# Non-local stage: values as four 32-column tiles, part of the row sums added by GpSimd, weights laid out ahead

**Trace summary.** The page is one execution under the profiler, slowest core; times in us unless marked ns, Lnnn a source line. Parts: engine busy times, 40 slices in busy tenths (PEclk is TensorE's granted clock), DMA queues, the critical chain, the costliest instruction groups (busy, mean ns, idle before and its releaser), DMA issues. The chain is left out here.

```text
span 849.6 us, 15663 instructions; the slowest of 8 cores (835.6 to 849.6 us)
## 1 busy us (share of the span) xinstructions
PE 690.5 (81%) x6543; PEld 350.5 (41%) x6543; DVE 536.3 (63%) x875; ACT 336.5 (40%) x716; POOL 149.7 (18%) x69
## 2 busy tenths in 40 slices
PE   7999999999998887999774567688856868862587
PEld 3622332332334666766532443233334323322465
DVE  3535665566544777899928554865684685598324
ACT  3223444444444538566313334155424235602112
POOL 5000000000002002899800000130040040011200
PEclk8759999999999999999986877979999989986559
DMA  3200000000000000000000000000000000000001
GB/s 63 67 14 1 1 1 1 1 2 1 1 1 1 2 2 1 3 3 3 3 1 0 1 2 0 1 0 1 1 1 0 1 0 1 1 0 0 3 2 40
DMA packets 14936, 4.82 MB, mean 6 GB/s; under 512 B 13267, under 2 KB 14867, under 8 KB 14867
## 3 DMA queue, kind: packets, MB, share of 16 engines
q1 hardware_dynamic: 13981, 3.67, 2.0%
q10 hardware_dynamic: 886, 0.16, 0.1%
HBM read 3.02 MB, written 0.80 MB: 5 GB/s over the span
## 5 line engine op out<-in xcount | busy, mean ns | idle before, releaser
L358 DVE TENSOR_REDUCE nl_part<-nl_banks 112x1 f32<-112x448 f32 x196 | 112.7, 619 | 91.9 <-PE nl_banks L202 91.6
L329 ACT ACTIVATE nl_probs<-nl_banks 128x448 f32<-128x448 f32 (+1 forms) x175 | 86.2, 542 | 122.7 <-PE nl_banks L243 122.7
L202 PE MATMUL nl_banks<-nl_phi,nl_theta 32*112 32x448 f32 x392 | 103.7, 619 | 0.0
L234 PE MATMUL nl_banks<-nl_theta,nl_phi 32*128 32x448 f32 (+1 forms) x350 | 98.4, 615 | 0.0
L257 PE MATMUL nl_banks<-nl_probs,nl_g 128*33 128x448 f32 (+1 forms) x350 | 89.1, 570 | 0.0
L925 POOL TENSOR_TENSOR nodes<-tri_area,tri_v2s 128x1792 f32<-128x1792 f32 x20 | 79.7, 4022 | 16.3 <-ACT tri_area L763 9.5
L925 DVE TENSOR_TENSOR tri_area<-tri_area,tri_banks 128x1792 f32<-128x1792 f32 x36 | 71.1, 2014 | 3.4 <-ACT tri_banks L829 3.2
L1280 PE MATMUL gat_banks<-gat_gather,nodes 128*64 128x98 f32 (+1 forms) x448 | 47.5, 364 | 28.4 <-POOL nodes L1485 14.3
L1480 POOL TENSOR_TENSOR nodes<-tokens,gat_rows 128x896 f32<-128x896 f32 x8 | 16.7, 2083 | 257.1 <-DVE tokens L1562 257.1
L1292 PE MATMUL gat_banks<-gat_xg,gat_wqk 128*128 128x480 f32 (+2 forms) x80 | 44.4, 645 | 12.5 <-DVE gat_xg L1511 12.5
L1280 PEld LDWEIGHTS gat_banks<-gat_gather,nodes 128*64 128x64 f32 x448 | 29.3, 166 | 55.6 <-issue 27.7
(11 more groups left out here) (233 smaller groups left out, 1166.9 us busy)
## 6 DMA issues: line engine op xcount, KB each, us to landing
out_dram<-fft_Y SPq DMA_DIRECT2D x8, 98.0 KB
gat_wvp<-in_graph_wvp_dram SPq DMA_DIRECT2D x2, 192.0 KB
nl_x_in<-in_x_dram SPq DMA_DIRECT2D x1, 320.0 KB
nl_x_in<-in_x_dram SPq DMA_DIRECT2D x1, 304.0 KB
nl_x_in<-in_x_dram SPq DMA_DIRECT2D x2, 128.0 KB, 4.1
gat_wqk<-in_graph_wqk_dram SPq DMA_DIRECT2D x1, 256.0 KB
fft_tab<-in_dft_dram SPq DMA_DIRECT2D x1, 146.0 KB, 2.1
tri_wo<-in_L_conv_Wo_dram SPq DMA_DIRECT2D x8, 8.0 KB
```

What stands on the lines that cost most here:

```text
L202: mm = pe.matmul(bank[0:TT, 0:NQ], projected[THETA][r:r + D, q:q + TT], projected[PHI][r:r + D, kc * NQ:(kc + 1) * NQ], start=True, stop=True)
L234: pe.matmul(at_of(c, m), projected[PHI][r:r + D, m * P:m * P + KT[m]], projected[THETA][r:r + D, cols], start=True, stop=False)
L329: act.activation(probs[0:KT[m], i % 4, :], ps[0:KT[m], S_BANKS[i % 3], 0:NQ], ACT.Exp).then_inc(probs_ready, 1)
L358: dve.tensor_reduce(part[:, t, kc:kc + 1], ps[0:TT, BANK[n], 0:NQ], AX.X, ALU.max).then_inc(dve_out, 1)
```

**Old kernel.**

- time, median of 3 runs: 850.49 us (847.03 to 913.3)
- profiled execution: its time, and its span on the slowest core: 851.36 us, 849.6 us
- spans of the 8 cores: 835.6 to 849.6 us
- non-local stage on that core: about 0 to 266 us
- busy in 100 to 150 us: PE 50.00, VectorE 31.77, ScalarE 22.09, GpSimd 0.00 us
- granted clock of TensorE in stretches of 5 us: 1.00 from 20 to 30; 0.68 in 30 to 35; 0.50 from 35 to 65; 0.90 in 65 to 70; 1.00 after it
- G matmuls (50 instructions): 30.22 to 39.39 us
- maxima of chunk 0 made by VectorE: done at 33.84 us
- scores of chunk 0 begin; copy of its sums begins: 39.69 us; 87.95 us
- copy of the sums of chunk 5 begins; output matmuls (Y) of chunk 6 begin: 237.03 us; 264.60 us

**Computes.**

```python
def _L0_conv_ref(x, w_theta, b_theta, w_phi, b_phi, w_g, b_g, w_out, b_out):
    b, h, w, c = x.shape                      # 8, 56, 56, 64
    xf = x.reshape(b, h * w, c)
    theta = jnp.einsum('bnc,cd->bnd', xf, w_theta) + b_theta   # d = 32
    phi = jnp.einsum('bnc,cd->bnd', xf, w_phi) + b_phi
    g = jnp.einsum('bnc,cd->bnd', xf, w_g) + b_g
    f = jax.nn.softmax(jnp.einsum('bnd,bmd->bnm', theta, phi), axis=-1)
    y = jnp.einsum('bnm,bmd->bnd', f, g)
    out = jnp.einsum('bnd,do->bno', y, w_out) + b_out
    return x + out.reshape(b, h, w, -1)
x = _L0_conv_ref(...)
...
```

**Change tried.**

- The values matmul loses its column of ones. Four key tiles (a quad) go to the four 32-column groups of TensorE, in one bank; it is issued after every second pair.
- The row sums: GpSimd adds the exponentials of tiles 0 to 17 of each chunk into one tile (17 adds of 128 x 448 float32), and a new job Z sums that tile and tiles 18 to 24 with matmuls against ones (8 of them); ScalarE copies the result. GpSimd waits ahead of its 15th add until VectorE has made the next chunk's rows of maxima.
- Twelve buffers of exponentials in place of 4; four score banks in place of 3; one values bank in place of 2.
- Y takes two matmuls per 128 tokens in place of one.
- Two maxima jobs beside each pair (three beside the last two pairs of a chunk); 8 of those of chunk 1 are made before the first chunk. G goes in four parts between the early jobs, and there are 3 and 6 more matmuls on a tile of zeros: before the first projection, and before the first R.
- The weights come in three transfers from arrays laid out on the host, in place of ten.

```diff
-    G = 15
+    G_PARTS = [range(0, 7), range(7, 14), range(14, 20), range(20, NK)]
+    QUADS = (NK + 3) // 4
+    quad = lambda q: range(4 * q, min(4 * q + 4, NK))
+    ADDED = 18
+    RESTS = 15
+    PROBS = 12
     THETA, PHI = 0, 1
     early = [("T", 0), ("T", 1), ("P", (THETA, 0)), ("P", (PHI, 0))]
+    AHEAD = 2
     for c in range(1, QC):
         early += [("T", c + 1)] * (c + 1 < QC) + [("P", (PHI, c))] + [("A", (0, c - 1, t)) for t in range(PER)]
-    early += [("A", (0, QC - 1, t)) for t in range(PER)] + [("P", (THETA, 1)), ("G", 0), ("G", 1), ("R", 0)]
+        early += [("G", c // 2 - 1)] * (c % 2 == 0) + [("P", (THETA, 1))] * (c == 2)
+        early += [("A", (1, c - QC + AHEAD, t)) for t in range(PER)] * (c >= QC - AHEAD)
+    early += [("A", (0, QC - 1, t)) for t in range(PER)] + [("G", 3), ("R", 0)]
     beside = [[] for _ in range(UNITS + 1)]
+    ahead = [("A", (c, kc, t)) for c in range(1, QC) for kc in range(QC) for t in range(PER)][AHEAD * PER:]
+    for n in range(UNITS):
+        many = 3 if n % PAIRS >= PAIRS - 2 else 2
+        beside[n], ahead = ahead[:many], ahead[many:]
             beside[first + PAIRS - 2].append(("R", c + 1))
         if c + 2 < QC:
-            beside[first + PAIRS // 2].append(("P", (THETA, c + 2)))
-        beside[min(first + PAIRS + 2, UNITS)].append(("Y", c))
+            beside[first + 2].append(("P", (THETA, c + 2)))
+        beside[first + PAIRS].append(("Z", c))
+        beside[min(first + PAIRS + 3, UNITS)].append(("Y", c))
-    OWNER = {"T": "act", "P": "act", "G": "act", "A": "dve", "R": "act", "Y": "dve"}
-    S_BANKS, SIDE_BANKS = (0, 1, 2), (3, 4, 5)
-    BANK = [n % 8 if n < len(early) else SIDE_BANKS[(n - len(early)) % 3] for n in range(len(JOBS))]
-    GROUP = [m[2] % 4 if n < len(early) else 2 + m[2] % 2 if what == "A" else None for n, (what, m) in enumerate(JOBS) for m in [m if what == "A" else (0, 0, 0)]]
+    OWNER = {"T": "act", "P": "act", "G": "act", "A": "dve", "R": "act", "Z": "act", "Y": "dve"}
+    S_BANKS, SIDE_BANKS, Y_BANK = (0, 1, 2, 3), (4, 5, 7), 6
+    R_BANK = 5
+    BANK = [R_BANK if n == len(early) - 1 else n % 8 if n < len(early) else SIDE_BANKS[(n - len(early)) % 3] for n in range(len(JOBS))]
+    place = {job: n for jobs in beside for n, job in enumerate(jobs)}
+    GROUP = [None if what != "A" else m[2] % 4 if n < len(early) else (2, 3, 1)[place[what, m]] for n, (what, m) in enumerate(JOBS)]
...
-        w4 = [sb("w_theta4", [C + 1, 4, D]), sb("w_phi4", [C + 1, 4, D])]
-        wg, wo = sb("wg", [C + 1, A]), sb("wo", [64 + A, C + 1])
+        w8 = sb("w_both", [C + 1, 8, D])
         less, ones_b = sb("less", [LESS, N], BF16), sb("ones_b", [LESS, P], BF16)
-        g = sb("g", [P, NK, A])
-        probs = sb("probs", [P, 4, NQ])
+        probs, added, ones = sb("probs", [P, PROBS, NQ]), sb("added", [P, 2, NQ]), sb("ones", [P, D])
         warm = sb("warm", [P, 512], BF16)
-        y = sb("y", [64 + A, 2, PER * 2, ROW])
+        y, ysum = sb("y", [P, 2, PER * 2, ROW]), sb("ysum", [P, 2, PER * 2, ROW])
...
-        MADE = 3
-        WARMING = 10
+        WARMING, WARM_AT_P, WARM_AT_R = 10, 3, 6
...
                     if m == (THETA, 0):
-                        pe.wait_ge(w_in, 16 * 4)
+                        pe.wait_ge(w_in, 16)
...
                 if what == "G":
-                    tiles = range(G) if m == 0 else range(G, NK)
-                    pe.wait_ge(wg_in, 16 * 2)
-                    pe.wait_ge(made, MADE)
-                    pe.wait_ge(act_out, emptied(AT["T", QC - 1])[1])
+                    tiles = G_PARTS[m]
+                    pe.wait_ge(wg_in, 16)
+                    pe.wait_ge(act_out, emptied(AT["T", min(2 * m + 1, QC - 1)])[1])
                     for t in tiles:
-                        mm = pe.matmul(bank[0:KT[t], (t - tiles[0]) * A:(t - tiles[0] + 1) * A], xT[:, t * P:t * P + KT[t]], wg[:, :], start=True, stop=True)
+                        mm = pe.matmul(bank[0:KT[t], (t - tiles[0]) * D:(t - tiles[0] + 1) * D], xT[:, t * P:t * P + KT[t]], wg[:, :], start=True, stop=True)
...
                     pe.wait_ge(y_ready, m + 1)
+                    pe.wait_ge(act_out, emptied(AT["Z", m])[1])
                     for k in range(PER):
-                        mm = pe.matmul(bank[:, k * (C + 1):(k + 1) * (C + 1)], y[:, m % 2, 2 * k:2 * k + 2, :].rearrange("p r w -> p (r w)"), wo[:, :], start=True, stop=True)
+                        for w, of in enumerate((y, ysum)):
+                            mm = pe.matmul(bank[:, k * (C + 1):(k + 1) * (C + 1)], of[:, m % 2, 2 * k:2 * k + 2, :].rearrange("p r w -> p (r w)"), wo[:, w, :], start=(k + w == 0), stop=(k == PER - 1 and w == 1))
+                if what == "Z":
+                    pe.wait_ge(probs_ready, tile_of(m, NK - 1) + 1)
+                    pe.wait_ge(adds_done, adds_of(m, ADDED - 1))
+                    summed = [(P, added[:, m % 2, :])] + [(KT[t], probs[0:KT[t], tile_of(m, t) % PROBS, :]) for t in range(ADDED, NK)]
+                    for k, (rows, tile) in enumerate(summed):
+                        r = 32 * (k % 4)
+                        mm = pe.matmul(bank[r:r + D, 0:NQ], ones[0:rows, :], tile, start=(k < 4), stop=(k + 4 >= len(summed)))
                 mm.then_inc(side_mm, 1)
             def at_of(c, m):
-                return ps[0:KT[m], S_BANKS[tile_of(c, m) % 3], 0:NQ]
...
-                    if i < 3:
+                    if i < 4:
                         free(S_BANKS[i])
                     else:
-                        pe.wait_ge(probs_ready, i - 2)
+                        pe.wait_ge(probs_ready, i - 3)
...
-            def values(n):
-                c, u = n // PAIRS, n % PAIRS
-                pe.wait_ge(probs_ready, tile_of(c, pair(u)[-1]) + 1)
-                if n == 0:
-                    pe.wait_ge(act_out, emptied(AT["G", 1])[1])
-                if u == 0 and c < 2:
-                    free(6 + c)
-                if u == 0 and c >= 2:
-                    pe.wait_ge(y_ready, c - 1)
-                for m in pair(u):
-                    r = 64 * (m % 2)
-                    mm = pe.matmul(ps[r:r + A, 6 + c % 2, 0:NQ], g[0:KT[m], m, :], probs[0:KT[m], tile_of(c, m) % 4, :], start=(m < 2), stop=(m >= NK - 2))
+            def values(c, q):
+                tiles = quad(q)
+                pe.wait_ge(probs_ready, tile_of(c, tiles[-1]) + 1)
+                if (c, q) == (0, 0):
+                    pe.wait_ge(act_out, emptied(AT["G", len(G_PARTS) - 1])[1])
+                    free(Y_BANK)
+                if c and q == 0:
+                    pe.wait_ge(y_ready, c)
+                for k, m in enumerate(tiles):
+                    mm = pe.matmul(ps[32 * k:32 * k + D, Y_BANK, 0:NQ], g[0:KT[m], m, :], probs[0:KT[m], tile_of(c, m) % PROBS, :], start=(q == 0), stop=(m + 4 >= NK))
                 mm.then_inc(pv_done, 1)
+            def warming(count):
+                for n in range(count):
+                    pe.matmul(ps[:, Y_BANK, :], warm[:, 0:P], warm[:, :], start=True, stop=True)
             pe.wait_ge(warm_ready, 1)
-            for n in range(WARMING):
-                pe.matmul(ps[:, 7, :], warm[:, 0:P], warm[:, :], start=True, stop=True)
-            for n in range(len(early)):
+            warming(WARMING)
+            for n in range(2):
                 side_job(n)
-            pe.wait_ge(wo_in, 64)
+            warming(WARM_AT_P)
+            for n in range(2, len(early) - 1):
+                side_job(n)
             scores(0)
+            free(Y_BANK)
+            warming(WARM_AT_R)
+            side_job(len(early) - 1)
+            pe.wait_ge(wo_in, 16)
             less_maxima(0)
             at = len(early)
             for n in range(UNITS + 1):
@@ -272,34 +299,30 @@
                 at += len(jobs)
                 if n + 1 < UNITS:
                     scores(n + 1)
-                for j in jobs[:2]:
-                    side_job(j)
+                for j in jobs:
+                    if JOBS[j][0] == "A":
+                        side_job(j)
                 if n + 1 < UNITS:
                     less_maxima(n + 1)
-                if n < UNITS:
-                    values(n)
-                for j in jobs[2:]:
-                    side_job(j)
+                if n < UNITS and (n % PAIRS % 2 or n % PAIRS == PAIRS - 1):
+                    values(n // PAIRS, n % PAIRS // 2)
+                for j in jobs:
+                    if JOBS[j][0] != "A":
+                        side_job(j)
...
-            for t, w, v in ((w4[THETA], w_theta, b_theta), (w4[PHI], w_phi, b_phi)):
-                act.dma_start(t[0:C, :, :], w.unsqueeze(1).broadcast_to([C, 4, D])).then_inc(w_in, 16)
-                act.dma_start(t[C:C + 1, :, :], v.unsqueeze(0).unsqueeze(0).broadcast_to([1, 4, D])).then_inc(w_in, 16)
-            act.wait_ge(cleared, 2)
-            act.dma_start(wg[0:C, 0:D], w_g).then_inc(wg_in, 16)
-            act.dma_start(wg[C:C + 1, 0:D], b_g.unsqueeze(0)).then_inc(wg_in, 16)
```

(108 more changed lines are left out.)

3 lines of the change are left out of this document (added).

**Predicted.** The prediction took TensorE to bound the stage and summed 850.5 - 24 (seven chunks) - 15 (clock) + 1 (early part, net) = 812 us; it predicted 813 us, range 800 to 831 us.

**Effect.** New time over old: 0.990, so faster.

The changed kernel took 841.87 us (median) against 850.13 us before, a ratio of 0.990 with a 95% interval of 0.987 to 0.993: about 9 us faster, where 37 us had been forecast. One of the four runs of each kernel was slow (886.6 and 913.3 us) and is left out of the ratio. In the profiled executions the slowest core, core 3 in both, has a span of 839.1 us for 849.6.

What follows compares the result with a forecast made beforehand.

Steps and rivals of the forecast that it cites:

- the first term: In the chunks of this stage: net 3.4 us saved a chunk, 24 us for seven.
- TensorE bounds the chunk: In this stage TensorE is busy all the time from 40 to 262 us; VectorE, ScalarE and GpSimd have room.
- Quads save 5.3 us a chunk: Values on TensorE: issued 7 times a chunk in place of 13, removing 6 x 0.88 = 5.3 us.
- The new job Z, the row sums, costs 1.8 us: Row sums on TensorE, each chunk: about two steps like those of the values, 1.8 us added.
- The longer output job Y costs 0.6 us: Output job on TensorE, each chunk: its greater length adds some 0.6 us.
- Fewer collisions of maxima jobs with the odd last tile give back 0.5 us: At the last tile of each chunk on TensorE: fewer collisions of maxima jobs give back about 0.5 us.
- Pairs without values between them cost nothing in the sum: Double pairs in each chunk: no cost entered the sum, only a possible ScalarE stall of some 2 us at worst.
- a stall of up to 2 us, for ScalarE: In each chunk: pairs without values leave ScalarE hardly any slack, a stall of some 2 us at worst.
- A steady clock is worth some 15 us in the first chunk: First chunk, 35 to 66 us: spread G, earlier maxima jobs and matmuls on zeros keep the clock up, some 15 us.
- The weights' fewer transfers save 1 us, the longer early list costs 2: Early part of the stage: fewer weight transfers save perhaps 1 us, the longer early list costs 2 us.
- GpSimd keeps up: GpSimd's 17 additions at half of 2.08 us take 18 us in a chunk of 26 us, so it isn't the bound.

Runs made afterwards that it cites:

- five executions with the same early part: The changed kernel and four edits of it (values two tiles at a time, 128 rows in Z, half-column reductions, small GpSimd additions): 841.87, 862.35, 834.6, 831.79, 828.74 us.
- six variants: Six edits of the changed kernel: values by twos, 128-row Z, half-column reductions, small GpSimd additions, zeros in the input wait, G as one block; 828.74 to 862.35 us.

**Why the prediction was wrong.**

Forecast were 813 us, from 24 us saved in seven chunks, 15 us by a clock that stays up in the first, and 1 us lost, net, elsewhere. Measured were 842 us. The main cause is that the first term came to nothing: a chunk takes 30.34 us after the change and 30.37 us before it. TensorE is its bound, and what the values freed there went, on the same engine, to the new row sums, the longer output job and stalls between the remaining steps.

On the slowest core the forecast had some 17 us ahead of the copy of the first chunk's sums (the clock and one chunk's 3.4 us, less 1) and some 21 us in the six chunks behind it. Measured were 7.0 us ahead of it, a loss of 1.4 us from there to the stage's end, and 4.9 us gained in the later stages, 10.5 us in all.

- **TensorE bounds the chunk: right, but for waits on VectorE.** With the values issued two tiles at a time again, everything else as changed, the period rose to 33.52 us; with GpSimd's additions nearly taken away it fell only to 29.99 us. The other engines follow, except that TensorE waits for VectorE's reductions in places, as told below.
- **Quads save 5.3 us a chunk: right, before stalls.** Four tiles of keys on the four column groups (a quad) take 0.89 us, two of them 0.88 us, and seven steps stand where thirteen did. The Trainium skill has it so: "TensorE: Matmul & The Clock Gate", the table "Why this matters for your kernels", says that matmuls with few output columns run side by side when each has its own column group. The trace agrees, for tiles that all have 128 rows.
- **The new job Z, the row sums, costs 1.8 us: too small, it is 2.5 us.** Counted were two rounds of four matmuls. The last key tile has 64 rows, and its matmul ran alone for 0.87 us. Reading 128 rows in it instead brought Z to 1.64 us, the period to 29.48 us, and the stage end 5.6 us forward.
- **The longer output job Y costs 0.6 us: it is 0.9 us** (1.93 us for 1.04): it has eight matmuls for four, and they run one after another.
- **Fewer collisions of maxima jobs with the odd last tile give back 0.5 us: right by itself, and outweighed.** With three maxima jobs for four that step fell by 0.7 us (3.10 to 2.39). But the pair behind it also has a third one, on rows that its scores use, and takes 1.89 us for 1.14.
- **Pairs without values between them cost nothing in the sum: wrong, they cost 1.6 us.** Three times a chunk two pairs follow each other and take 3.09, 2.69 and 2.69 us where 2.28 had been counted: four maxima jobs in a row meet three PSUM banks, which VectorE has yet to empty. With values behind every pair again each pair took 1.14 us; with the reductions over half of the columns the double pairs took 2.86, 2.47 and 2.46 us, so 0.7 of these 1.6 us hang on the length of VectorE's reductions; what the rest waits for isn't shown. The forecast named a stall of up to 2 us, for ScalarE, and left it out of the sum. Scores with maxima jobs and subtraction together went from 16.8 to 18.5 us, 1.7 us more.
- **Sum for a chunk:** -5.2 + 2.5 + 0.9 + 1.7 = -0.1 us; -3.4 us had been forecast.
- **A steady clock is worth some 15 us in the first chunk: right in size, but the slowest core didn't get it.** Two cores that run the same instructions up to that point show the size: core 3 of the changed kernel, at the 1.2 GHz level from 15 to 40 us, copied the first chunk's sums at 80.93 us; core 3 in the run with 128 rows in Z's last matmul, below full clock only in 30 to 35 us (0.66), at 65.95 us. The step that failed is that the clock would stay up: on core 3 it fell between 10 and 15 us, ahead of the first G matmul (18.51 us). Before the change all eight cores had fallen there as well (0.50 to 0.64), and the forecast counted the clock from 35 us on only. The missing share of core 3's clock, summed over stretches of 5 us up to 70 us, makes 20.5 us before and 17 us after (an estimate), so the clock gives some 3.5 of the 7.0 us by which the first copy came sooner. The rest fits the first chunk, which has the quads but no Z yet (5.2 less 1.7 us). On core 0, which kept 2.4 GHz until 35 us, the copy came 13.4 us sooner (67.83 us for 81.19).
- **Why core 3 fell: in part shown.** It had waited 2.05 us for the second part of the input. Of 40 cores in five executions with the same early part, the six that waited 1.47 us or more all lost clock (five down to 0.50 in 15 to 20 us); of the 34 that waited up to 1.31 us one fell to 0.50 there. Filling that wait with matmuls on zeros gave an execution without such falls and 836.8 us, 5 us less, which the intervals don't separate from 841.9 us. That the wait alone decides isn't shown: one core waited 1.31 us and kept its clock, one waited 1.25 us and lost it.
- **The weights' fewer transfers save 1 us, the longer early list costs 2: not separated.** On core 3 the first projection began at 7.80 us for 9.84, where it had waited 2.30 us for a weight transfer; but the third group of transposes began at 11.52 us for 11.53, now behind the wait for the input.
- **GpSimd keeps up: right.** An addition takes 1.13 us; taking nearly all of its work away moved the stage end by 2.3 us.
- **Not foreseen: 5 us from unchanged code.** On core 3 the stages behind this one took 577.6 us for 582.5 us; all of it lies in the last stage (57.5 us for 52.0), where the clock came back sooner. It isn't one execution's luck: with the changed program and its six variants 54 of 56 cores took 51.4 to 52.3 us there.

**What to carry to other kernels.**

When matmuls are packed tighter on the engine that bounds a loop, price on that same engine what takes over the dropped column, and what the dropped steps hid: here each step of values was also the pause in which VectorE emptied the banks. Keep the tiles of a packed group alike; here one tile with 64 rows among ones with 128 cost a whole round, 0.87 us. And where the slowest of eight cores is the metric, read the clock of all cores, from the first us on, before a gain from a higher clock is counted.

**What the runs showed of the hardware that was not expected.**

- Matmuls on four column groups run side by side with 128 rows each (0.89 us for eight instructions); one with 64 rows among them runs alone, 0.87 us. With 128 rows in it Z fell from 2.50 to 1.64 us.
- VectorE's instructions that read two SBUF tiles, and some that read one, take longer while a GpSimd addition is on: 0.78 us for 0.42 us, and 1.03 us for 0.19 us. The Trainium skill ("SBUF — State Buffer", section "SBUF: two separate sides") describes a pair of ports that the two engines lock for a whole instruction. The trace agrees: with GpSimd's additions cut to 8 columns the durations were back at 0.42 and 0.19 us. The rest that the change gives GpSimd, ahead of its 15th addition of a chunk, guards only the making of the rows of maxima.
- The eight cores, on one program, part ways early: in the changed kernel two are at the 1.2 GHz level from 15 to 40 us, and three at 2.4 GHz until 35 us.
- The last stage, the same code, took 57.5 us from its first matmul on core 3 before, and 52.0 us after; in the kernel before six of eight cores took over 55 us, after it none. The timelines of TensorE, first before and then after:

```profile
815.73 3.14 PE L1878 MATMUL fft_banks<-fft_S,fft_w 128*128 128x420 f32 x4 [0.70 <-DVE fft_S L1950]
819.58 3.17 PE L1878 MATMUL fft_banks<-fft_S,fft_w 128*128 128x420 f32 x4 [0.71 <-ACT fft_S L1929]
824.75 6.17 PE L1886 MATMUL fft_banks<-ident,fft_S 64*29 64x64 f32 x116 [2.00 <-DVE fft_S L1938]
```

```profile
808.64 3.14 PE L1917 MATMUL fft_banks<-fft_S,fft_w 128*128 128x420 f32 x4 [0.70 <-DVE fft_S L1989]
812.48 1.68 PE L1917 MATMUL fft_banks<-fft_S,fft_w 128*128 128x420 f32 x4 [0.70 <-ACT fft_S L1968]
816.86 3.43 PE L1925 MATMUL fft_banks<-ident,fft_S 64*29 64x64 f32 x116 [2.70 <-DVE fft_S L1977]
```

The granted clock is 0.50 in the first of these groups in both kernels; in the second it is 0.50 before and 1.00 after, in the third 0.53 and 1.00. Ahead of them, in a row of 512 matmuls at the stage's start, stand pauses of 0.4 to 1.1 us, put down to "issue": 4.3 us of them before and 2.4 us after. Over eight executions (before, after, and the six variants) the two go together: with up to 2.9 us of such pauses the stage took 51.4 to 52.3 us (55 cores), with 3.1 us 55.1 and 55.4 us (two), with 4.0 to 4.6 us 55.7 to 57.5 us (six), but once 52.4 us. That the program's new length shifts the pauses, and they the clock, fits, but wasn't tried.
